# Ordering the projections of an attention block by keys first, storing and staging the first group of heads in parts

### What does this kernel compute?

```python
h = _layernorm(x, axis=-1) * (1 + ca) + sa
q = (h @ Wq.T + bq).reshape(B, T, H, D)
k = (h @ Wk.T + bk).reshape(B, T, H, D)
v = (h @ Wv.T + bv).reshape(B, T, H, D)
q = apply_rope(q)
k = apply_rope(k)
scores = jnp.einsum('bthd,bshd->bhts', q, k) / np.sqrt(D)
attn = jax.nn.softmax(scores, axis=-1)
out = jnp.einsum('bhts,bshd->bthd', attn, v).reshape(B, T, C)
x = x + ga * (out @ Wo.T + bo)
```

### What was edited?

Each pair of rotations takes the keys ahead of the queries. The first four heads of the first sequence are stored part by part as they become ready, on three semaphores, and staged in pieces. GpSimd cuts one tensor at a time and two of its buffer memsets come first. The second sequence is normalised by ScalarE instead of VectorE. The values of all blocks come after all projections, with the bias added by a second matmul and the eviction done by ScalarE. The loads of four constants go behind the staging of groups 1 and 2.

```diff
@@ SyncE
-            sp.dma_start(wv_sb[:, :], wvT).then_inc(in_proj, 16)
-            sp.dma_start(bv_sb[:, :], bv.partition_broadcast(P)).then_inc(in_proj, 16)
             sp.dma_start(x_sb[:, KT:2 * KT, :], x_t[:, KT:2 * KT, :]).then_inc(in_x[1], 16)
-            sp.dma_start(wo_sb[:, :], woT).then_inc(in_consts, 16)
-            sp.dma_start(bo_sb[:, :], bo.partition_broadcast(P)).then_inc(in_consts, 16)
-            sp.dma_start(rw_sb[:, :], router_w).then_inc(in_consts, 16)
-            sp.dma_start(rb_sb[:, :], router_b.partition_broadcast(P)).then_inc(in_consts, 16)
+            sp.dma_start(wv_sb[:, :], wvT).then_inc(in_v, 16)
+            sp.dma_start(bv_sb[:, :], bv.partition_broadcast(P)).then_inc(in_v, 16)
...
-            sp.wait_ge(part_hi, 4)
-            sp.wait_ge(part_mid, 4)
-            sp.wait_ge(part_lo, 4)
-            store_rows(sp, 0, slice(0, HG * D), rows_out)
-            sp.wait_ge(rows_out, 16 * N_STORES)
-            sp.wait_ge(ones_ok, 16 * NBUF * 2)
-            stage(sp, 0, 0)
-            store_rows(sp, 0, slice(HG * D, H * D), rows_out)
-            sp.wait_ge(rows_out, 16 * N_STORES * 2)
-            stage(sp, 1, 1)
-            stage(sp, 2, 2)
+            first = slice(0, HG * D)
+            low_keys, high_keys = slice(0, TB), slice(TB, T)
+            sp.wait_ge(part_hi, 1)
+            store_keys(sp, 0, first, 0, low_keys, first_rows[0])
+            sp.wait_ge(part_mid, 1)
+            store_keys(sp, 0, first, 1, low_keys, first_rows[0])
+            sp.wait_ge(part_hi, 2)
+            store_queries(sp, 0, first, 0, first_rows[1])
+            sp.wait_ge(part_lo, 1)
+            store_keys(sp, 0, first, 2, low_keys, first_rows[0])
+            sp.wait_ge(part_mid, 2)
+            store_queries(sp, 0, first, 1, first_rows[1])
+            sp.wait_ge(part_hi, 3)
+            store_keys(sp, 0, first, 0, high_keys, first_rows[2])
+            sp.wait_ge(part_lo, 2)
+            store_queries(sp, 0, first, 2, first_rows[1])
+            sp.wait_ge(ones_ok, 16 * NBUF * 2)
+            sp.wait_ge(first_rows[0], 48)
+            stage_keys(sp, 0, 0, 0)
+            sp.wait_ge(part_mid, 3)
+            store_keys(sp, 0, first, 1, high_keys, first_rows[2])
+            sp.wait_ge(first_rows[1], 48)
+            stage_queries(sp, 0, 0, 0)
+            stage_queries(sp, 0, 0, 1)
+            sp.wait_ge(part_lo, 3)
+            store_keys(sp, 0, first, 2, high_keys, first_rows[2])
+            others = slice(HG * D, H * D)
+            for part in range(3):
+                store_queries(sp, 0, others, part, rows_out)
+            sp.wait_ge(first_rows[2], 48)
+            stage_keys(sp, 0, 0, 1)
+            for part in range(3):
+                store_keys(sp, 0, others, part, slice(0, T), rows_out)
+            sp.wait_ge(rows_out, 16 * 6)
+            stage(sp, 1, 1)
+            stage(sp, 2, 2)
+            sp.wait_ge(part_lo, 4)
+            for part in range(3):
+                store_queries(sp, 1, slice(0, H * D), part, rows_out)
+            sp.dma_start(wo_sb[:, :], woT).then_inc(in_consts, 16)
+            sp.dma_start(bo_sb[:, :], bo.partition_broadcast(P)).then_inc(in_consts, 16)
+            sp.dma_start(rw_sb[:, :], router_w).then_inc(in_consts, 16)
+            sp.dma_start(rb_sb[:, :], router_b.partition_broadcast(P)).then_inc(in_consts, 16)
...
@@ GpSimd
+            for k in range(2 * NBLK):
+                take_rest(k)
+                low_parts(k)
...
-            for n in range(NBLK):
-                cut(n)
@@ ScalarE
+            def normalise_late(tiles):
+
+
+                act.wait_ge(ln_mean, 1)
+                for t in tiles:
+                    act.activation(xn[:, t, :], x_sb[:, t, :], ACT.Identity, bias=shifted_mean[:, t - KT:t - KT + 1],
+                                   scale=rstd[:, t:t + 1]).then_inc(ln_done, 1)
+
+            def values(n):
+
+                act.wait_ge(v_mm, n + 1)
+                act.copy(v_all[:, n * BT:(n + 1) * BT, :], bank_v0[n % 2].rearrange("p (t c) -> p t c", t=BT)).then_inc(v_ok, 1)
...
             first_parts(0)
             middle_parts(0)
-            modulate_h(2)
             first_parts(1)
-            modulate_h(3)
+            normalise_late(range(KT, KT + BT))
             middle_parts(1)
             first_parts(2)
+            normalise_late(range(KT + BT, NT))
             middle_parts(2)
+            modulate_h(2)
             first_parts(3)
+            modulate_h(3)
             middle_parts(3)
+            for k in range(2 * B, 2 * NBLK):
+                first_parts(k)
+                middle_parts(k)
+                values(k - 2 * B)
@@ VectorE
             statistics(1)
-            normalise(1)
             dve.wait_ge(in_proj, 16 * N_PROJ)
             dve.wait_ge(in_rope, 32)
             rope(0)
+            dve.wait_ge(ln_rstd, 2)
+            dve.scalar_tensor_tensor(out=shifted_mean[:, :], in0=mv[:, KT:NT, 0], scalar=-1.0, in1=rstd[:, KT:NT],
+                                     op0=ALU.mult, op1=ALU.mult).then_inc(ln_mean, 1)
             rope(1)
-            value_bias(0)
-            value_bias(1)
+            rope(2)
+            rope(3)
@@ TensorE
+                    pe.matmul(out_v, hT[:, tok:tok + P], wv_sb[:, :], start=True, stop=False)
+                    mm = pe.matmul(out_v, ones_w[0:1, :], bv_sb[0:1, :], start=False, stop=True)
...
             transpose_x(2)
             transpose_x(3)
-            project_v(0)
-            project_v(1)
-
+            project(2)
+            project(3)
...
+            pe.wait_ge(in_v, 16 * N_V)
+            pe.wait_ge(const_ok, 2)
+            pe.wait_ge(hT_ok, NBLK)
+            for n in range(NBLK):
+                project_v(n)
```

More of the change, by code:

```diff
@@ L138, in block_program @@
         rstd = sb("rstd", [P, NT])
+        shifted_mean = sb("shifted_mean", [P, KT])
         neg_max = [sb(f"neg_max{i}", [P, MAXU]) for i in range(NBUF)]
@@ L207, in block_program @@
         bank_x = bank_e[:, 2 * TB:3 * TB]
+        bank_h = [bank_o[:, :], bank_x]
+        bank_v0 = [bank_o[:, :], bank_x]
         bank_w = [bank_m[0][:, 0:TB], bank_m[0][:, TB:2 * TB], bank_m[1][:, 0:TB], bank_x]
@@ L216, in block_program @@
         in_mod = sem("in_mod")
+        in_ident = sem("in_ident")
         in_proj = sem("in_proj")
+        in_v = sem("in_v")
         in_consts = sem("in_consts")
@@ L222, in block_program @@
         zeroed = sem("zeroed")
+        ones_set = sem("ones_set")
         const_ok = sem("const_ok")
@@ L236, in block_program @@
         ln_done = sem("ln_done")
+        ln_mean = sem("ln_mean")
         xT_mm = sem("xT_mm")
@@ L247, in block_program @@
         v_ok = sem("v_ok")
+        first_rows = [sem(f"first_rows{k}") for k in range(3)]
         rows_out = sem("rows_out")
@@ L314, in block_program @@
         TOP_BASE = (0, 2 * (NBLK - 1) * BT + 4)
-        N_MODIN, N_PROJ, N_CONST, N_LATE = 2, 5, 4, 2
-        N_ZEROED = 1 + NBUF
+        N_MODIN, N_PROJ, N_V, N_CONST, N_LATE = 2, 2, 2, 4, 2
+        N_ZEROED = NBUF
         REGULAR = [(p, n) for p in range(2) for n in range(NBLK)]
@@ L349, in group_of, with store_keys, store_queries @@
             return u // (2 * HG) * 2 + u % 2
+        def store_keys(eng, b, heads, part, cols, done):
+            count, terms = heads.stop - heads.start, len(range(TERMS)[K_ROWS[part]])
+            eng.dma_start(k_rows[b, heads, K_ROWS[part], cols],
+                          k_part[heads, part, 2 * b:2 * b + 2, :].rearrange("p j t -> p (j t)")[:, cols]
+                          .unsqueeze(1).broadcast_to([count, terms, cols.stop - cols.start])).then_inc(done, 16)
+        def store_queries(eng, n, heads, part, done):
+            count, terms = heads.stop - heads.start, len(range(TERMS)[Q_ROWS[part]])
+            eng.dma_start(q_rows[n, heads, Q_ROWS[part], :],
+                          q_part[heads, part, n, :].unsqueeze(1).broadcast_to([count, terms, TB])).then_inc(done, 16)
@@ L351, in store_rows @@
         def store_rows(eng, b, heads, done):
-            count = heads.stop - heads.start
             for part in range(3):
[L355 to L359, removed]
-                for j in range(2):
-                    eng.dma_start(q_rows[2 * b + j, heads, Q_ROWS[part], :],
-                                  q_part[heads, part, 2 * b + j, :]
-                                  .unsqueeze(1).broadcast_to([count, terms, TB])).then_inc(done, 16)
+                store_keys(eng, b, heads, part, slice(0, T), done)
@@ new lines, in store_rows, with stage_queries, stage_keys @@
+                for j in range(2):
+                    store_queries(eng, 2 * b + j, heads, part, done)
+        def stage_queries(sp, m, p, half):
+            low = half * HALF
+            sp.dma_start(Qs[p][low:low + ROWS, :, :],
+                         q_rows.rearrange("n r e t -> (n r) e t")[bass.ds(m * (HG * D), HG * D), :, :]
+                         .rearrange("(h d) e t -> (d e) h t", h=HG)).then_inc(staged[p], 16)
```

(101 more changed lines are left out.)

### What did one profiled run look like?

How to read it: one execution, slowest core, us unless ns; L and a number is a source line. 1 busy time by engine, 2 the same in 40 slices (tenths; PEclk the granted TensorE clock), 3 DMA queues, 4 the chain that set the end, 5 groups by cost and what they waited for, 6 DMA issues and landing times.

```text
span 635.2 us, 11579 instructions
## 1 busy us (share of the span) xinstructions
PE 558.2 (88%) x3099; PEld 260.1 (41%) x3099; DVE 547.9 (86%) x829; ACT 459.3 (72%) x819; POOL 95.2 (15%) x137
## 2 busy tenths in 40 slices
PE   3765599799999999998999999897879999999996
PEld 3330012122222222122222223424658888888885
DVE  5879889979999999799999997546559999999996
ACT  1240178768887888688878886575649999999996
POOL 2681101201110151011101110200000000000000
PEclk9895579979999999799999999898779999999999
DMA  6059504403341244133412412102055454444532
GB/s 195 5 106 344 114 3 101 101 21 83 102 100 47 54 101 102 34 66 101 101 51 50 100 52 83 68 18 79 2 148 164 128 155 137 151 146 134 157 123 66
DMA packets 52689, 61.81 MB, mean 97 GB/s; under 512 B 7228, under 2 KB 34252, under 8 KB 52664
## 3 DMA queue, kind: packets, MB, share of 16 engines
q1 hardware_dynamic: 50216, 58.37, 33.8%
q10 hardware_dynamic: 2448, 3.15, 1.4%
HBM read 45.46 MB, written 15.99 MB: 97 GB/s over the span
## 4 chain that ended last, share of the span: by engine, by line
PE 57%; DVE 21%; issue 8%; DMA 5%; SPq 4%; ACT 2%; POOL 2%; DVEq 1%; ACTq 0%; POOLq 0%
PE bank_o L1175 14%; DVE neg_max L895 14%; PE bank_e L1162 8%; PE bank_m L1152 5%; PE bank_m L1295 4%; PE bank_m L1296 4%; PE bank_m L1297 4%; PE bank_e L1305 3%; PE bank_e L1308 3%; PE bank_e L1306 3%; SPq L361 1%; DMA q_rows<-q_part 1%; DMA x_sb<-in_x 1%; PE bank_o L1308 1%; PE bank_o L1305 1%
## 5 line engine op out<-in xcount | busy, mean ns | idle before, releaser
L704 ACT ACTIVATE prob<-bank_e 128x512 f32<-128x512 f32 x512 | 268.2, 606 | 102.9 <-PE bank_e L1162 101.4
L895 DVE TENSOR_REDUCE neg_max<-bank_m 128x1 f32<-128x1024 f32 x256 | 295.6, 1215 | 20.4 <-PE bank_m L1152 19.5
L1152 PE MATMUL bank_m<-Ks,Qs 48*128 48x512 bf16 x512 | 140.1, 416 | 30.6 <-DVE neg_max L895 24.4
L1162 PE MATMUL bank_e<-Qs,Ks 50*128 50x512 bf16 x512 | 154.1, 399 | 7.0 <-ACT prob L704 5.4
L1175 PE MATMUL bank_o<-prob,Vs 128*32 128x512 f32 x1024 | 141.3, 626 | 4.0 <-DVE attn L915 3.5
L1162 PEld LDWEIGHTS bank_e<-Qs,Ks 50*128 50x128 bf16 x512 | 39.8, 94 | 164.5 <-ACT prob L704 145.7
L763 ACT CAST g_hi<-g_sb 128x512 fp32r<-128x512 f32 x128 | 78.4, 621 | 22.6 <-DVE g_sb L1058 17.6
L1058 DVE TENSOR_TENSOR g_sb<-g_sb,cb 128x512 f32<-128x512 f32 x128 | 85.1, 690 | 10.9 <-DMA cb<-comb_rows 7.2
L1066 DVE TENSOR_TENSOR g_lo<-g_sb,g_hi 128x512 fp32r<-128x512 f32 x128 | 85.2, 691 | 4.6 <-ACT g_hi L763 2.2
L754 ACT ACTIVATE g_sb<-bank_m,bias 128x512 f32<-128x512 f32 x128 | 85.4, 689 | 3.7 <-PE bank_m L1297 2.5
L435 POOL TENSOR_TENSOR high_w<-raw_w,ones_w 128x256 fp32r<-128x256 f32 x32 | 19.8, 618 | 292.5 <-DMA raw_w<-in_w 292.5
(11 more groups left out here) (143 smaller groups left out, 436.3 us busy)
## 6 DMA issues: line engine op xcount, KB each, us to landing
cb<-comb_rows SPq DMA_DIRECT2D x64, 256.0 KB, 3.3
Qs<-q_rows SPq DMA_DIRECT2D x32, 192.0 KB, 4.1
Ks<-k_rows SPq DMA_DIRECT2D x32, 192.0 KB, 4.4
raw_w<-in_w SPq DMA_DIRECT2D x32, 128.0 KB, 2.3
high_rows<-high_w SPq DMA_DIRECT2D x16, 256.0 KB, 2.1
low_rows<-low_w SPq DMA_DIRECT2D x16, 256.0 KB, 2.5
w_hi<-high_rows SPq DMA_DIRECT2D x16, 256.0 KB, 2.6
w_lo<-low_rows SPq DMA_DIRECT2D x16, 256.0 KB, 2.9
```

The costliest lines, as they stand in the source:

```text
L704: act.activation(prob[:, at:at + wide, :], bank_e[:, bank * TB:(bank + wide) * TB].rearrange("p (a t) -> p a t", t=TB), ACT.Exp, scale=flo ...
L895: dve.tensor_reduce(neg_max[q][:, r:r + 1], bank_m[r % 2][:, :], AX.X, ALU.max, negate=True).then_inc(max_ok, 1)
L1152: mm = pe.matmul(bank_m[r % 2][:, half * TB:(half + 1) * TB], Qs[q][rows, hh, t * P:(t + 1) * P], Ks[q][rows, hh, :], start=True, stop=True)
L1162: pe.matmul(bank_e[:, bank * TB:(bank + 1) * TB], Ks[p][rows, hh, at * P:(at + 1) * P], Qs[p][rows, hh, :], start=True, stop=True).then_in ...
```

### How long did it take before?

| what | value |
|---|---|
| median of three runs | 639.57 us |
| the profiled execution, its own time | 636.98 us |
| its span | 635.2 us |
| granted TensorE clock, mean | 0.932 |
| TensorE busy | 558.2 us (88%) |
| VectorE busy | 547.9 us (86%) |
| ScalarE busy | 459.3 us (72%) |
| GpSimd busy | 95.2 us (15%) |
| VectorE's maxima, 256 of 1215 ns | 295.6 us |
| longest wait of ScalarE for a first score | 28.7 us |

### What happened to the run time?

Change in run time: +3.0%.

The kernel became slower: 658.85 us median of four runs (655.31 to 662.68) against 639.56 us before, ratio 1.0305, 95% interval 1.0218 to 1.0391. The profiled execution after took 660.96 us with a span of 659.1 us and a granted clock of 0.903; before, the three values were 636.98, 635.2 and 0.932. So the two traces differ by 23.9 us, the medians by 19.3.

What follows compares the result with a forecast made beforehand. The prediction took the kernel to be bound by its beginning until the passes over the heads; 1.8 us lost at the start and 2.1 won at the gap gave nearly nothing, likeliest 639.0 us, range 634.5 to 644.5.

Steps and rivals of the forecast that it cites:

- late constants: Start of the first pass: a crowded queue keeps the constants until 56 us, maxima start 7 us late, 644.5 us; slower 0.28.
- The passes behind the beginning are untouched: Passes over the heads, after the first maxima: claimed to stay as they were, no time won or lost there.
- The values should be ready by 44 us: Beginning, before the first maxima: values, moved behind all projections, ready by 44 us.
- The constants land at about 51 us and hold the first maximum: TensorE before its first maximum: four constants, issued behind stores and stagings, start the maxima near 51 instead of 49.2 us.
- The parts earlier: Beginning: last part of the first sequence 4 to 5 us earlier, group 0 staged at about 36 us instead of 48.5.
- the gap of 2.1 us closed: Between group 0's sixteen maxima and six of group 1: the wait for group 1's staging goes, winning 2.1 us.
- the near zero that the sum had named: Whole beginning: 1.8 us lost at the start, 2.1 won at the gap, hence nearly nothing; within 0.5% had chance 0.40.
- The denser TensorE work of the beginning: Rival in the experiments: its clock debt is paid in the passes; sixteen copies then keep 639 to 641 us; no chance given.

### Why was the prediction wrong?

The prediction gave 639.0 us (634.5 to 644.5) and named late constants as the way to a slower kernel, with 644.5 us. Measured were 658.85 against 639.56 before. The main cause is that ScalarE's loop over the heads, moved back by 13 instructions, had code loaded again in every turn and ScalarE stood still at each jump back; the second is that the values were ready at 57.3 us. The steps of the prediction:

- **The passes behind the beginning are untouched.** This is the step that failed most, and the main cause of the slowdown. No line of the passes changed, but 13 more instructions on ScalarE ahead of its loop over the heads moved the loop's code. After the change ScalarE stands still 3.0 to 3.4 us at each of three jumps back, with 15 instruction loads on a queue that had none before in that stretch; TensorE stops behind it and then runs at the lower clock for part of the time. In the profiled executions the passes took 14.9 us longer, of 23.7 us in all. Sixteen tiny copies added to the kernel before, in idle time of ScalarE, made it 12.6 us slower (650.04 against 637.49 us), with the same loads and stalls. Forty-eight such copies added to the changed kernel made it 14.5 us faster (644.34 against 658.85), without them. The kernel before took 637.49 us beside the runs with copies and 639.56 beside the change, so about 2 us of the 14.5 can be the occasion. On one occasion, and both times without the bias matmul, the forty-eight copies won 13.7 us (650.86 to 637.18). The Trainium skill, page "Runtime: NRT & Kernel Launch", section "Instruction fetch mechanics", says that a taken branch to a page of code outside the resident window has to fetch it before execution goes on. The trace of the change agrees in kind: of five loads per turn three lie around the jump, with the stall. By the same section a block is 16 KiB; the loads seen here are 0.12 MB in 15, about 8 KB each, so for this queue the measured size counts. That the body at this position takes up more pieces of code than stay resident is argued, not shown; shown are the loads and the stalls, and that both come and go with the position.
- **The values should be ready by 44 us.** Wrong: the last were evicted at 57.3. The prediction gives no price for the added bias matmul. Before, a block of four value tiles took 1.1 us. With the bias matmul it took 3.3 us, and 5.8 once the clock had fallen to 0.50 (1.2 GHz) at about 44 us. The tail of matmuls ran from 37.9 to 56.6 us. With the bias matmul taken out (and the values left without bias) the first maximum started at 53.4 instead of 58.0 us, and the kernel took 650.86 us, 8.0 less. Even there the last block was evicted only at 48.7 us, though its products ended at 43.8: ScalarE had its cuts of the second sequence in between, which the step left out too. VectorE's addition, which it replaced, cost 0.69 us per block.
- **The constants land at about 51 us and hold the first maximum.** Near: in the changed kernel the last was issued at 46.35 and took 6.2 us, so it landed at 52.6, hidden behind the values. With the bias matmul out, the trace names it as what the first maximum waits for. So even without the late values the earlier staging of group 0 could not start the maxima sooner than before (49.2 us).
- **The parts earlier, and the gap of 2.1 us closed.** Both right. The last piece of group 0 was issued for staging at 31.4 us instead of 43.2 and landed at 34.4 instead of 48.4 (forecast: 36), and group 1's maxima follow without a wait. With both causes of the loss removed (no bias matmul, the loop moved on by 48 small copies) the kernel takes 637.18 against 637.49 us. There 2.0 us are lost at the start of the maxima (51.2 against 49.2); at the second turned shift 1.6 of them are back (92.2 against 91.8 us), where 2.1 were forecast for the gap. This is the near zero that the sum had named: the sum was that of a kernel without the two costs it overlooked.

The denser TensorE work of the beginning did not cause the loss in the passes: the sixteen copies alone brought most of it, and the forty-eight took it away with that work in place. But the clock made the stalls dearer. It fell behind them (from 190 to 200 us after the change it was 0.86, from 200 to 250 us 0.93, before 1.00 in both), and a step with a stall of 3.0 to 3.4 us took 6.1 to 6.4 us longer than the same step with the forty-eight copies. The clock also fell to 0.66 at 180 to 185 us after the change and to 0.51 at 255 to 260 us before, both without a stall; what brings these falls was not isolated. The lower clock also made the late value matmuls slower.

What stays open: why a value product and the one-row matmul in turn take longer than products of one kind was not isolated. Nor was it tried how few instructions before the loop bring the extra loads. Against its place in the kernel before, the loop turns without them when it lies 61 instructions further back, and with them at 13 and 16.

### What carries over to other kernels?

An engine's loop can lose time through instructions added ahead of it. When a stretch that nobody touched is slower, look for "issue" waits at every turn of the loop and count the instruction loads in that stretch; then shift the loop with harmless instructions in idle time, up and down, to see whether that is the reason. And price a helper matmul on an engine that has no slack by a trace, not by its size: a bias of one row took 0.41 us, as long as the product it was added to, and that product had itself grown from 0.27 to 0.42 us.

### What did the runs show of the hardware?

- A loop of 293 ScalarE instructions turned without loads at its jumps back from one position and from another 61 instructions further back, and with five loads of about 8 KB per turn when moved back by 13 or 16 instructions; ScalarE then stood still 2.9 to 3.5 us at each jump back.
- Float32 products with 128 and with 1 row, alternating, took 0.41 to 0.42 us each at the full clock and 0.72 at the half, where the products with 128 rows alone took about 0.27 (1.1 us for four).
- TensorE's clock went to 0.50 at about 44 us after continuous work since 27.6 us. With the bias matmul out, TensorE had nothing to do from 43.8 us on, and the clock was 0.80 at 42 to 45 us and 0.50 from 45 us too. In the passes it fell after pauses of 2.3 to 2.9 us, but also in stretches without them (0.51 at 255 to 260 us before).
